# A ViT block on one core: v of the last two steps ahead of both steps' gates, and gate turns between convolution blocks

## The chip, the cores and the metric

The kernel runs on one core of a Trainium2 chip. The metric is the device time in microseconds, the median of three runs. Instructions run on TensorE (PE), the vector engine (DVE), ScalarE (ACT), GpSimd (POOL) and SyncE (SP, which only issues DMAs); each works through its own queue in order and waits on semaphores.

## What is computed

64 images of 96 x 96 are cut into 36 patches each and embedded (D = 192, with a class token, so 37 tokens). Then a Hyena block and a tree-shaped feed-forward block follow, each on a layer norm and added to its input. The part that matters here, from the reference:

```python
z = (u @ W_lin.T + b_lin).transpose(0, 2, 1)
z = jax.lax.conv_general_dilated(z, conv_w, window_strides=(1,), padding=[(K - 1, K - 1)], feature_group_count=z.shape[1], dimension_numbers=('NCH', 'OIH', 'NCH'))[..., :L] + conv_b[None, :, None]
xs = [z[:, i * d:(i + 1) * d] for i in range(ORDER)]
v = z[:, ORDER * d:] + u.transpose(0, 2, 1)
...
for i in range(ORDER):
    v = v + jax.nn.softmax(xs[i], axis=1) * _fft_conv(h[i][None], v, Bmat[i])
v = v.transpose(0, 2, 1)
return v + v @ W_out.T + b_out
```

`xs` give the two gates (a softmax over channels), `v` is what is convolved along the 37 tokens, once for each of two orders. The second convolution needs the result of the first.

## The kernel before, in words

**Tiles and steps.** The 2304 patch rows lie in 19 tiles of 126 rows, in five steps: tiles 0 to 3, 4 to 7, 8 to 11, 12 to 15, 16 to 18. Two tiles are a pair and hold seven images. The 576 channels of z (and 21 for the tree) are five chunks of 128: chunks 0 to 2 hold the gates, 3 and 4 hold v.

**An event** is one step and one chunk. PE projects it (`in_project`, 504 columns, 288 in the last step), ACT applies the last tap of the short convolution on its way from PSUM (`last_tap`), DVE the two others (`first_taps`), POOL mends two positions of each image (`position_0`). The events' order is an order written out by hand, a double loop over (g, c), and every engine runs the same loop: in slot (g, c) it handles the event, then the transposes and other work that tables assign to that slot. Before, step g's chunks come in order 0 to 4, but in the last step 3, 4, 0, 1, 2 (`order`).

**From z to tokens.** PE turns a tile's gates (`turn_gates`, three transposes) and its v (`turn_v`). DVE takes the gates' maxima (`maxima`), ACT the exponentials (`exponentials`), DVE the reciprocals (`inverse_sums`), POOL scales (`softmax_scale`; the last three tiles on DVE). DVE adds u to v (`v_tokens`) into a staging slot. Tile t's slot was that of tile t - 4, so `slot_free` waits until that pair has been written to memory; tiles 12 to 15 and 18 have slots of their own.

**Through DRAM.** The convolution wants images side by side with tokens on partitions. SP writes staged tiles to DRAM (`to_memory`, `write_pair`) and reads them back in the new order (`from_memory`, `read_pair`, three DMAs for each lot of images) into the buffer VG. Tiles 0 to 9 travel as whole rows, v and gates together. From tile 10 on (`SPLIT`) v and gates travel apart. The gates of tiles 12 to 15 are written and read by POOL, all else by SP.

**The convolution.** 16 blocks (2 orders of 8 channel blocks), each of 16 matmul instructions, one PSUM bank a block, eight banks in turn. DVE gates each block (`gating`: product with the gate, then the sum with v). The first six blocks are gated in two parts: images 0 to 41 first, then, once all gates are in, images 42 to 63. Block 8 takes block 0's bank and block 0's result, so it waits for both parts of block 0. Two calls of matmuls whose result is not used (`warm_up`) stand after the last block and one ahead of the first. Then PE turns v back (`v_turn`), projects it (`project`), and the tree follows.

## Time and profile before

| | before |
|---|---|
| median of three runs | 187.22 us (186.69 to 188.89) |
| the profiled execution, its own time | 187.22 us |
| its span (first to last instruction) | 184.8 us |
| TensorE clock granted, mean | 0.98 of full |
| busy, of the span: PE, DVE, ACT, POOL | 167.0, 127.9, 77.8, 54.7 us |
| DMA | 26.88 MB, 145 GB/s over the span |

Times in the rows are microseconds from the span's start. `L1201` is line 1201 of the kernel. A timeline row gives start, duration, engine, line, operation, output and inputs, count, and in brackets the idle time before and what ended it. What lies between the span and the time of the run is start and end of the execution, 2.4 us.

### The profile page before, as it was taken

What the parts mean: (1) busy time and instruction counts of PE and PEld (TensorE: products, weight loads), DVE (VectorE), ACT (ScalarE), POOL (GpSimd) and SP (SyncE); (2) the same over time, 40 slices, a digit from 0 to 9 for tenths busy, and PEclk for the clock granted to TensorE, in tenths of its full rate; (3) what the DMA queues carried; (4) which work ended last, traced back from release to release, by engine and by line L of the source; (5) the groups of instructions that cost most, each with busy time, mean ns of one, the idle gap of its engine ahead of it and who ended that gap; (6) DMA issues with size and microseconds to landing.
All of it is one profiled execution on the core that took longest, in us unless ns stands there. A gap on an engine that the chain in (4) does not pass through costs nothing.

```text
span 184.8 us, 2956 instructions
## 1 busy us (share of the span) xinstructions
PE 167.0 (90%) x932; PEld 135.4 (73%) x932; DVE 127.9 (69%) x378; ACT 77.8 (42%) x212; POOL 54.7 (30%) x101
## 2 busy tenths in 40 slices
PE   6699969999999999999976769999999989969992
PEld 2599846775777767754545656999999778959991
DVE  4274725665688859867998955887997657867641
ACT  2100021237975596467592653000000078897431
POOL 7602020004103354336567492400000004335200
PEclk9999999999999999999999966999999999999999
DMA  6999768987771248424856978592000000000544
GB/s 198 344 386 404 279 142 184 174 163 198 208 240 45 65 153 245 127 36 149 228 135 206 219 219 253 165 181 52 0 5 0 0 0 2 4 0 0 119 140 150
DMA packets 19622, 26.88 MB, mean 145 GB/s; under 512 B 5370, under 2 KB 14562, under 8 KB 19275
## 3 DMA queue, kind: packets, MB, share of 16 engines
q1 hardware_dynamic: 18808, 24.59, 47.5%
q0 software_dynamic: 656, 1.73, 3.6%
q10 hardware_dynamic: 144, 0.39, 0.8%
q8 instruction: 7, 0.11, 0.3%
q14 instruction: 7, 0.06, 0.1%
HBM read 19.39 MB, written 7.31 MB: 145 GB/s over the span
## 4 chain that ended last, share of the span: by engine, by line
PE 72%; ACT 9%; DVE 7%; issue 4%; DMA 3%; POOL 2%; SPq 1%; DVEq 0%; ACTq 0%; POOLq 0%
PE bank L1201 18%; PE bank L1066 17%; PE bank L1100 16%; ACT zc L721 4%; DMA xbuf<-in_xT 3%; PE bank L1261 3%; PE bank L1115 3%; PE bank L1235 3%; PE bank L1236 2%; PE bank L1260 2%; PE bank L1050 2%; DVE zc L811 2%; DVE nmax L819 1%; ACT stage L681 1%; DVE zc L814 1%
## 5 line engine op out<-in xcount | busy, mean ns | idle before, releaser
L1201 PEld LDWEIGHTS bank<-VG,toep_sb 111*111 111x111 f32 x256 | 31.6, 181 | 2.3 <-issue 1.4
L1201 PE MATMUL bank<-VG,toep_sb 111*111 111x128 f32 (+1 forms) x256 | 32.6, 292 | 0.0
L721 ACT COPY zc<-bank 64x144 f32<-64x144 f32 (+1 forms) x51 | 13.3, 262 | 35.9 <-PE bank L1222 34.8
L1100 PE MATMUL bank<-uTA,wlinA_sb 128*128 128x504 f32 (+5 forms) x50 | 23.7, 556 | 1.0 <-ACT uTB L647 0.7
L662 ACT ACTIVATE zc<-bank,convw_sb 128x504 f32<-128x504 f32 (+5 forms) x25 | 18.2, 734 | 14.5 <-PE bank L1100 14.5
L1100 PE MATMUL bank<-uTB,wlinB_sb 128*128 128x504 f32 (+5 forms) x50 | 23.4, 549 | 0.0
L811 DVE SCALAR_TENSOR_TENSOR zc<-bank,convw_sb,zc 128x490 f32<-128x490 f32 (+3 forms) x25 | 16.9, 678 | 8.2 <-ACT zc L662 8.2
L1066 PE MATMUL bank<-wproj_sb,VG 128*127 128x192 f32 x120 | 21.0, 327 | 0.5 <-DVE h L771 0.4
L1066 PEld LDWEIGHTS bank<-wproj_sb,VG 128*127 128x127 f32 x120 | 19.6, 189 | 2.3 <-issue 2.3
L1066 PE MATMUL bank<-wproj_sb,xbuf 128*127 128x192 f32 x108 | 19.6, 331 | 1.6 <-DMA wproj_sb<-in_wproj 0.8
L1066 PEld LDWEIGHTS bank<-wproj_sb,xbuf 128*127 128x127 f32 x108 | 17.7, 191 | 3.8 <-issue 1.5
L599 POOL TENSOR_SCALAR stage<-stage,rsum 127x192 f32<-127x192 f32 x24 | 18.1, 768 | 6.7 <-DVE rsum L831 6.7
L814 DVE SCALAR_TENSOR_TENSOR zc<-bank,convw_sb,zc 128x476 f32<-128x476 f32 (+3 forms) x25 | 16.8, 670 | 0.9
L681 ACT ACTIVATE stage<-bank,nmax 127x192 f32<-127x192 f32 x28 | 11.5, 418 | 13.1 <-DVE nmax L819 13.0
L1100 PEld LDWEIGHTS bank<-uTB,wlinB_sb 128*128 128x128 f32 (+1 forms) x50 | 9.1, 182 | 10.2 <-issue 9.6
L631 POOL TENSOR_SCALAR vareps<-mv 127x2 f32<-127x2 f32 (+1 forms) x10 | 2.4, 240 | 44.3 <-DVE mv L974 37.8
L771 DVE TENSOR_TENSOR zc<-bank,VG 111x512 f32<-111x512 f32 (+4 forms) x23 | 12.1, 524 | 4.1 <-PE bank L1201 3.9
L1115 PE MATMUL bank<-ident_sb,zc 128*127 128x128 f32 x57 | 10.4, 305 | 3.8 <-ACT stage L681 2.1
L771 DVE TENSOR_TENSOR h<-bank,h 127x384 f32<-127x384 f32 (+1 forms) x14 | 7.3, 527 | 9.4 <-PE bank L1236 6.3
L1115 PEld LDWEIGHTS bank<-ident_sb,zc 128*127 128x127 f32 x57 | 8.9, 211 | 6.3 <-issue 4.0
L610 POOL TENSOR_TENSOR zc<-zc,kz 128x28 f32<-128x28 f32 (+3 forms) x25 | 5.6, 233 | 26.3 <-DVE zc L811 26.3
L1235 PE MATMUL bank<-woutA_sb,zc 128*127 128x214 f32 x38 | 10.5, 358 | 2.9 <-ACT zc L721 1.6
(112 smaller groups left out, 276.7 us busy)
## 6 DMA issues: line engine op xcount, KB each, us to landing
VG<-in_xT SPq DMA_DIRECT2D x10, 381.0 KB, 8.3
xbuf<-in_xT SPq DMA_DIRECT2D x8, 381.0 KB, 16.3
token_rows<-stage SPq DMA_DIRECT2D x5, 567.0 KB
VG<-token_rows SPq DMA_DIRECT2D x15, 189.0 KB
toep_sb<-filter_rows SPq DMA_DIRECT2D x3, 660.8 KB
out_rows<-h SPq DMA_DIRECT2D x9, 189.0 KB
toep_sb<-filter_rows SPq DMA_DIRECT2D x3, 327.8 KB
strip_sb<-filter_rows SPq DMA_DIRECT2D x3, 327.8 KB
```

The source lines that it names most:

```text
L599: ins = nc.gpsimd.tensor_scalar(s, s, rsum[:, t, i:i + 1], None, ALU.mult)
L662: nc.scalar.activation(zc[0:m, g % 2, ch, cols], z_bank(n)[0:m, cols], ACT.Identity, bias=convw_sb[0:m, ch, 3:4], scale=convw_sb[0:m, ch, ...
L681: nc.scalar.activation(gates(t)[:, :, i, :], xs_bank(t)[0:ROWS, i * D:(i + 1) * D].rearrange("p (g d) -> p g d", g=GROUPS), ACT.Exp, bias= ...
L721: nc.scalar.copy(to, src[:, :, 1:]).then_inc(vT_copied, 1)
L771: return nc.vector.tensor_tensor(o, a, b, op)
L811: nc.vector.scalar_tensor_tensor(dst[:, :, 1:], src[:, :, 0:PATCHES - 1], convw_sb[0:m, ch, 1:2], dst[:, :, 1:], ALU.mult, ALU.add).then_i ...
L814: nc.vector.scalar_tensor_tensor(dst[:, :, 2:], src[:, :, 0:PATCHES - 2], convw_sb[0:m, ch, 0:1], dst[:, :, 2:], ALU.mult, ALU.add).then_i ...
L1066: ins = mm(tok_bank(t)[0:ROWS, 0:D], images(t)[:, c * ROWS:(c + 1) * ROWS], wproj_sb[:, c, :], start=(c == 0), stop=(c == KCH - 1))
L1100: ins = mm(z_bank(n)[0:m, cols], w[0:rows, c0:c0 + m], src[0:rows, g % 2, cols], start=a, stop=not a)
L1115: ins = nc.tensor.transpose(xs_bank(t)[0:ROWS, c * 128:(c + 1) * 128], zc[:, g % 2, c, rows_of(t)], ident_sb[:, :])
L1201: ins = mm(y_block(n)[:, :, j:j + wide], toep[i][:, d, :], V3[:, :, d:d + wide], start=True, stop=True)
L1235: mm(dst, vTA[s % 2][:, cols], woutA_sb[:, :], start=True, stop=False)
```

## The change

It reorders the events (`EVENTS`): for the last two steps chunks 3 and 4 (v) of both come first, then chunks 0 to 2 (gates) of both. Tables assign turns, exponentials, sums and v tokens to slots. v of tiles 8 and 9 is turned in slot (3, 0), of 10 to 15 in the three slots after, of 16 to 18 in (3, 4); the gates of tiles 12, 13 and 14 in (4, 2) to (4, 4), and those of tiles 15 to 18 between halves of the first two convolution blocks (`BETWEEN`). The wait for v's readings moves to just after the turn of tile 15. v and gates travel apart from tile 8 on, all on SP: v of 8 to 11, 12 to 15, 16 to 18, then gates of 8 to 11, of 12 and 13, of 14 and 15, of 16 to 18. POOL issues no DMA there and takes over the memsets of vTB from DVE. One warm-up call ahead of the convolution goes, and one of two behind it. Tiles 16 and 17 get slots in the buffer of wproj. The normalisations of tiles 16 to 18 and their rsqrt come a few slots earlier. The other edits follow from this (bank order, semaphore counts).

```diff
-SPLIT = 3 * BATCH - 2
+SPLIT = 2 * BATCH
...
+        SPARE = STEPS[-2][0]
         spare = xflat[0:ROWS, 0:(BATCH + 1) * ROW].rearrange("p (t d) -> p t d", t=BATCH + 1)
+        spare_w = wproj_sb[0:ROWS].rearrange("p a b -> p (a b)")[:, 0:2 * ROW].rearrange("p (t d) -> p t d", t=2)
...
-        WARM_START, WARM_MOVE = 2, 1
+        WARM_START = 2
...
+        EVENTS = ([(g, c) for g in range(LAST - 1) for c in range(len(ZCH))]
+                  + [(g, c) for g in (LAST - 1, LAST) for c in (3, 4)] + [(g, c) for g in (LAST - 1, LAST) for c in range(3)])
+
+        GATES_AT = {(g + 1, c): [STEPS[g][k] for k in ks] for g in range(LAST - 1) for c, ks in ((1, [0]), (2, [1]), (3, [2, 3]))}
+        GATES_AT.update({(LAST, 2): [12], (LAST, 3): [13], (LAST, 4): [14]})
+        GATES_AT.update({(LAST + 1, c): [15 + c] for c in range(4)})
+        V_AT = {at_: ts for at_, ts in GATES_AT.items() if at_[0] < LAST - 1}
+        V_AT.update({(LAST - 1, c): [8 + 2 * c, 9 + 2 * c] for c in range(4)})
+        V_AT[LAST - 1, 4] = STEPS[LAST]
+        EXPS_AT = {at_: ts for at_, ts in GATES_AT.items() if at_[0] < LAST - 1}
+        EXPS_AT.update({(LAST - 1, c + 1): GATES_AT[LAST - 1, c] for c in (1, 2, 3)})
+        EXPS_AT.update({(LAST, 3): [12], (LAST, 4): [13], (LAST + 1, 0): [14, 15], (LAST + 1, 1): [16], (LAST + 1, 2): [17], (LAST + 1, 3): [18]})
+        SUMS_AT = {(g, c + 1): ts for (g, c), ts in GATES_AT.items() if g < LAST}
+        SUMS_AT.update({(LAST, 3): [12], (LAST, 4): [13], (LAST + 1, 0): [14], (LAST + 1, 1): [15], (LAST + 1, 2): [16],
+                        (LAST + 1, 3): [17], (LAST + 1, 4): [18]})
...
-            return pairs_of(g)[c - 2:c - 1] if g < len(STEPS) and c >= 2 else []
+        def turned_at(g, c):
+
+            if g >= LAST - 1:
+                return pairs_of(LAST) if (g, c) == (LAST - 1, 0) else []
+            return pairs_of(g + 1)[c - 2:c - 1] if c >= 2 else []
+
+        def normalised_at(g, c):
+            if (g, c) == (LAST - 2, 4):
+                return STEPS[LAST]
+            return at(g + 1, 2 * c - 2) + at(g + 1, 2 * c - 1) if c and g < LAST - 1 else []
...
 
-            if t == TILES - 1:
-                return spare[:, BATCH:BATCH + 1]
-            return (spare if t // BATCH == LAST - 1 else stage)[0:ROWS, t % BATCH:t % BATCH + n]
+            if t >= SPARE:
+                m = (0, 1, 2, 3, 0, 1, 4)[t - SPARE]
+                return (spare_w if DVE_SCALES <= t < DVE_SCALES + 2 else spare)[:, m:m + n]
+            return stage[0:ROWS, t % BATCH:t % BATCH + n]
...
-        Y_BANKS = [0, 1, 4, 5, 7, 2, 3, 6]
+        Y_BANKS = [1, 2, 5, 4, 0, 7, 3, 6]
...
-            split, image = SPLIT // 2 * PAIR_IMAGES, DVE_SCALES // 2 * PAIR_IMAGES
-            sp.wait_ge(vtok_ready, SPLIT + 2)
-            to_memory(sp, v_rows, SPLIT, 2, 0, v_written[2])
-            read_pair(sp, SPLIT // 2 - 1)
+            image = [t // 2 * PAIR_IMAGES for t in (SPLIT, SPARE, SPARE + 2, DVE_SCALES)] + [IMAGES]
+            sp.wait_ge(vtok_ready, SPARE)
+            to_memory(sp, v_rows, SPLIT, BATCH, 0, v_written[0])
+            sp.wait_ge(v_written[0], 16)
+            from_memory(sp, v_rows, image[0], 2 * PAIR_IMAGES, 0, v_in)
             sp.wait_ge(vtok_ready, DVE_SCALES)
-            to_memory(sp, v_rows, SPLIT + 2, BATCH, 0, v_written[0])
-            sp.wait_ge(v_written[2], 16)
-            from_memory(sp, v_rows, split, PAIR_IMAGES, 0, v_in)
+            to_memory(sp, v_rows, SPARE, BATCH, 0, v_written[1])
             sp.wait_ge(vtok_ready, TILES)
-            to_memory(sp, v_rows, DVE_SCALES, 2, 0, v_written[1])
-            to_memory(sp, v_rows, TILES - 1, 1, 0, v_written[1])
-            sp.wait_ge(gate_ready, SPLIT + 2)
-            to_memory(sp, gate_rows, SPLIT, 2, D, g_written[2])
-            sp.wait_ge(v_written[0], 16)
-            from_memory(sp, v_rows, image - 2 * PAIR_IMAGES, 2 * PAIR_IMAGES, 0, v_in)
-            sp.wait_ge(v_written[1], 16 * 2)
-            from_memory(sp, v_rows, image, IMAGES - image, 0, v_in)
+            to_memory(sp, v_rows, DVE_SCALES, 2, 0, v_written[2])
+            to_memory(sp, v_rows, TILES - 1, 1, 0, v_written[2])
+            sp.wait_ge(v_written[1], 16)
+            from_memory(sp, v_rows, image[1], 2 * PAIR_IMAGES, 0, v_in)
+            sp.wait_ge(v_written[2], 16 * 2)
+            from_memory(sp, v_rows, image[3], IMAGES - image[3], 0, v_in)
+            sp.wait_ge(gate_ready, SPARE)
+            to_memory(sp, gate_rows, SPLIT, BATCH, D, g_written[0])
+            sp.wait_ge(g_written[0], 16)
+            from_memory(sp, gate_rows, image[0], 2 * PAIR_IMAGES, 1, g_mid)
+            sp.wait_ge(gate_ready, SPARE + 2)
+            to_memory(sp, gate_rows, SPARE, 2, D, g_written[1])
+            sp.wait_ge(g_written[1], 16)
+            from_memory(sp, gate_rows, image[1], PAIR_IMAGES, 1, g_in)
+            sp.wait_ge(gate_ready, DVE_SCALES)
+            to_memory(sp, gate_rows, SPARE + 2, 2, D, g_written[2])
+            sp.wait_ge(gate_last, TILES - DVE_SCALES)
+            to_memory(sp, gate_rows, DVE_SCALES, 2, D, g_written[3])
+            to_memory(sp, gate_rows, TILES - 1, 1, D, g_written[3])
             sp.wait_ge(g_written[2], 16)
-            from_memory(sp, gate_rows, split, PAIR_IMAGES, 1, g_mid)
-            sp.wait_ge(gate_last, TILES - DVE_SCALES)
-            to_memory(sp, gate_rows, DVE_SCALES, 2, D, g_written[1])
-            to_memory(sp, gate_rows, TILES - 1, 1, D, g_written[1])
-            sp.wait_ge(g_written[1], 16 * 2)
-            from_memory(sp, gate_rows, image, IMAGES - image, 1, g_in)
+            from_memory(sp, gate_rows, image[2], PAIR_IMAGES, 1, g_in)
+            sp.wait_ge(g_written[3], 16 * 2)
+            from_memory(sp, gate_rows, image[3], IMAGES - image[3], 1, g_in)
...
             pool.wait_ge(gate_ready, DVE_SCALES)
-            to_memory(pool, gate_rows, SPLIT + 2, BATCH, D, g_written[0])
-            pool.wait_ge(g_written[0], 16)
-            from_memory(pool, gate_rows, (SPLIT + 2) // 2 * PAIR_IMAGES, 2 * PAIR_IMAGES, 1, pool_in)
+            for k in range(2):
+                nc.gpsimd.memset(vTB[k][64:128, :], 0.0).then_inc(vTB_ready, 1)
+            pool.wait_ge(vTB_ready, 2)
+            for k in range(2):
+                nc.gpsimd.memset(vTB[k][64:65, :], 1.0).then_inc(vTB_ready, 1)
...
+                if s >= 2 and ch in (0, 3):
+
+                    act.wait_ge(xs_ready if ch == 0 else v_ready, STEPS[s - 1][0])
...
-                    for t in at(g + 1, 2 * c - 2) + at(g + 1, 2 * c - 1) if c else []:
...
+                    for t in normalised_at(g, c):
...
+                    if g < LAST:
+                        for t in SUMS_AT.get((g, c), []):
+                            inverse_sums(t)
+                    for t in GATES_AT.get((g, c), []):
+                        maxima(t)
...
+                    for t in V_AT.get((g, c), []):
+                        v_tokens(t)
...
-            for k in range(2):
-                nc.vector.memset(vTB[k][64:128, :], 0.0).then_inc(wout_ready, 1)
-            dve.wait_ge(wout_ready, 4)
-            for k in range(2):
-                nc.vector.memset(vTB[k][64:65, :], 1.0).then_inc(wout_ready, 1)
...
-            dve.wait_ge(pool_in, 16 * GROUPS)
-            dve.wait_ge(g_in, 16 * GROUPS)
+            dve.wait_ge(g_in, 16 * GROUPS * 3)
...
-                    if (g, c) == (LAST, len(ZCH) - 1):
-                        node_sums()
...
-            warm_up(WARM_MOVE, rewarm)
-            pe.wait_ge(pairs_in, PAIRS_IN)
-            pe.wait_ge(v_in, 16 * GROUPS * 3)
+            node_sums()
+
+            BETWEEN = {(0, 0): [15], (0, 4): [16], (1, 0): [17], (1, 4): [18]}
             n = 0
             for i in range(ORDERS):
                 pe.wait_ge(toep_made, GROUPS * (3 if i else 1))
                 for k in range(NBLK):
-                    if n == 4:
+                    if n in (2, 3, 4):
+
+                        pe.wait_ge(zc_ready, len(EVENTS) - 4 + n - 1)
...
                     for j in range(BLK):
+                        for t in BETWEEN.get((n, j), []):
+                            turn_gates(t)
+                        if n == 0 and j == 0:
+                            pe.wait_ge(vtok_ready, TILES)
+                            pe.wait_ge(pairs_in, PAIRS_IN)
+                            pe.wait_ge(v_in, 16 * GROUPS * V_READS)
...
-            warm_up(2, rewarm, into=Y_BANKS[0])
+            warm_up(1, rewarm, into=Y_BANKS[0])
 
             pe.wait_ge(v_added, n)
-            pe.wait_ge(wout_ready, 6)
+            pe.wait_ge(wout_ready, 2)
+            pe.wait_ge(vTB_ready, 4)
...
```

## Rows read from the trace of the kernel before

**Rows 1.** The page, busy time of each engine and its share of the span.
```profile
PE 167.0 (90%) x932; PEld 135.4 (73%) x932; DVE 127.9 (69%) x378; ACT 77.8 (42%) x212; POOL 54.7 (30%) x101
```
**Rows 2.** The chain that ended last: start, duration, engine, tile, line, count.
```profile
87.30 0.33 PE bank L1115 x3
...
90.50 1.70 PE bank L1100 x4
...
111.70 1.71 PE bank L1050 x2
113.41 32.48 PE bank L1201 x256
145.88 1.72 PE bank L1050 x4
147.60 0.40 PE bank L1222 x4
```
**Rows 3.** Timeline of TensorE's weight loads, 110.5 to 116, where the convolution starts.
```profile
113.22 2.95 PEld L1201 LDWEIGHTS bank<-VG,toep_sb 111*111 111x111 f32 x19 [1.40 <-issue]
```
**Rows 4.** Timeline of SP, 82 to 126: a write (L390), then its reading (L402).
```profile
89.00 0.31 SPq L390 DMA_DIRECT2D token_rows<-stage  x1
92.91 1.19 SPq L402 DMA_DIRECT2D VG<-token_rows  x3
...
99.42 1.19 SPq L402 DMA_DIRECT2D VG<-token_rows  x3
101.03 0.32 SPq L390 DMA_DIRECT2D v_rows<-xbuf  x1
...
103.65 0.47 SPq L390 DMA_DIRECT2D v_rows<-stage  x1
...
106.36 4.19 SPq L402 DMA_DIRECT2D VG<-v_rows  x6
...
119.31 1.21 SPq L402 DMA_DIRECT2D VG<-gate_rows  x3
```
**Rows 5.** Timeline of DVE, 74 to 122: taps, normalisation, maxima, v tokens.
```profile
86.39 0.71 DVE L814 SCALAR_TENSOR_TENSOR zc<-bank,convw_sb,zc 128x476 f32<-128x476 f32 x1
...
91.19 0.38 DVE L797 TENSOR_SCALAR u<-h,mv,rstd 127x192 f32<-127x192 f32 x1
...
93.83 1.16 DVE L819 TENSOR_REDUCE nmax<-bank 127x2 f32<-127x384 f32 x2
...
94.99 0.35 DVE L771 TENSOR_TENSOR stage<-bank,u 127x192 f32<-127x192 f32 x1
...
102.34 0.35 DVE L771 TENSOR_TENSOR xbuf<-bank,u 127x192 f32<-127x192 f32 x1
```
**Rows 6.** Timeline of POOL, 60 to 126: scalings of tiles 6 and 7, gate DMAs.
```profile
85.96 3.01 POOL L599 TENSOR_SCALAR stage<-stage,rsum 127x192 f32<-127x192 f32 x4
...
111.50 0.94 POOL L390 DMA_DIRECT2D gate_rows<-xbuf  x1 [0.30 <-POOL xbuf L599]
117.52 2.26 POOL L402 DMA_DIRECT2D VG<-gate_rows  x3 [5.09 <-DMA gate_rows<-xbuf]
```
**Rows 7.** Timeline of DVE, 119 to 152: first late gating; products of blocks 12, 13.
```profile
127.27 0.34 DVE L771 TENSOR_TENSOR zc<-bank,VG 111x176 f32<-111x176 f32 x1 [0.20 <-DMA VG<-gate_rows]
...
139.95 0.69 DVE L771 TENSOR_TENSOR zc<-bank,VG 111x512 f32<-111x512 f32 x1 [0.57 <-PE bank L1201]
...
141.94 0.69 DVE L771 TENSOR_TENSOR zc<-bank,VG 111x512 f32<-111x512 f32 x1 [0.57 <-PE bank L1201]
```
**Rows 8.** Windows: stretch, length, PE, PEld, DVE, ACT, POOL busy, PE clock, DMA share, GB/s.
```profile
99.50:107.50 8.00, 5.22 (x32) 4.26 (x31) 6.76 (x23) 3.90 (x15) 4.38 (x10) 1.00 0.77 205
107.65:114.48 6.83, 5.41 (x17) 3.75 (x18) 3.57 (x12) 2.62 (x13) 4.12 (x6) 0.50 0.76 201
```
**Rows 9.** Timeline of DVE, 119 to 152: last gating and the copies of turned v.
```profile
147.14 0.46 DVE L771 TENSOR_TENSOR toep_sb<-VG,zc 111x288 f32<-111x288 f32 x1
148.02 0.99 DVE L959 COPY zc<-bank 64x144 f32<-64x144 f32 x3 [0.43 <-PE bank L1222]
```

More of the change, by code:

```diff
@@ L243, in build @@
         v_written = [sem(f"v_written{k}") for k in range(3)]
-        g_written = [sem(f"g_written{k}") for k in range(3)]
+        g_written = [sem(f"g_written{k}") for k in range(4)]
         v_in, g_in = sem("v_in"), sem("g_in")
-        pool_in = sem("pool_in")
         g_mid = sem("g_mid")
+        vTB_ready = sem("vTB_ready")
         part_gated, part_added = sem("part_gated"), sem("part_added")
@@ L301, in pairs_of, with event @@
             return list(range(STEPS[g][0] // 2, STEPS[g][-1] // 2 + 1))
-        def order(g, k):
-            return (k + 3) % len(ZCH) if g == LAST else k
+        def event(g, c):
+            return EVENTS[len(ZCH) * g + c]
+        GATES_IN = [max(n for n, (s, ch) in enumerate(EVENTS) if s == g and ch <= 2) + 1 for g in range(LAST + 1)]
+        V_IN = [max(n for n, (s, ch) in enumerate(EVENTS) if s == g and ch >= 3) + 1 for g in range(LAST + 1)]
         def projected(ch):
@@ L604, in position_0 @@
                 n = len(ZCH) * g + c
-                ch, (cols, imgs) = order(g, c), columns(g)
+                s, ch = event(g, c)
+                cols, imgs = columns(s)
                 m = ZCH[ch][1]
@@ L698, in _ @@
                         last_tap(g, c)
-                    for p in turned_in(g + 1, c):
+                    for p in turned_at(g, c):
                         u_evac(p)
@@ L702, in _ @@
                         blocks(n)
-                    for t in back(g - 1, c - 1 if len(STEPS) - 2 <= g < len(STEPS) else c):
+                    for t in EXPS_AT.get((g, c), []):
                         exponentials(t)
@@ L801, in first_taps @@
                 n = len(ZCH) * g + c
-                ch, (cols, imgs) = order(g, c), columns(g)
+                s, ch = event(g, c)
+                cols, imgs = columns(s)
                 m = ZCH[ch][1]
-                dst = zc[0:m, g % 2, ch, 1:cols.stop].rearrange("p (b l) -> p b l", l=PATCHES)
+                dst = zc[0:m, s % 2, ch, 1:cols.stop].rearrange("p (b l) -> p b l", l=PATCHES)
                 src = z_bank(n)[0:m, 1:cols.stop].rearrange("p (b l) -> p b l", l=PATCHES)
@@ L1088, in in_project @@
                 n = len(ZCH) * g + c
-                (c0, _), (cols, _) = ZCH[order(g, c)], columns(g)
-                m = projected(order(g, c))
+                s, ch = event(g, c)
+                (c0, _), (cols, _) = ZCH[ch], columns(s)
+                m = projected(ch)
                 if n == len(ZCH) - 1:
                     pe.wait_ge(w_centred, 4)
-                pe.wait_ge(uT_copied, 2 * (pairs_of(g)[-1] + 1))
+                pe.wait_ge(uT_copied, 2 * (pairs_of(s)[-1] + 1))
                 if n == THREE:
@@ L1099, in in_project @@
                 for w, src, rows, a in ((wlinA_sb, uTA, 128, True), (wlinB_sb, uTB, 128, False)):
-                    ins = mm(z_bank(n)[0:m, cols], w[0:rows, c0:c0 + m], src[0:rows, g % 2, cols], start=a, stop=not a)
+                    ins = mm(z_bank(n)[0:m, cols], w[0:rows, c0:c0 + m], src[0:rows, s % 2, cols], start=a, stop=not a)
                 ins.then_inc(z_ready, 1)
@@ L1158, in _ @@
                 turn(p, u_ready, uT_ready, uT_copied)
-            for g in range(len(STEPS) + 1):
+            for g in range(len(STEPS)):
                 for c in range(len(ZCH)):
```

83 lines of the change are left out of this document (37 added, 46 removed).

## Prediction, made before the changed kernel had run

> **What bounds the kernel now.** I read the page first: TensorE is busy for nine tenths of the span [rows 1], so a change pays where TensorE waits or where its stages are strung together. The chain of waits then shows the stretch that the diff touches: one warm-up call, the 256 matmul instructions of the convolution without a gap from 113.4 to 145.9, two more warm-up calls, and the first turn of v at 147.6 [rows 2]. The reader should see that the convolution is one solid block, so its start, a hole in it, or what follows its last block are all that can move the end.
>
> What sets its start: the weight loads of TensorE were idle for 1.4 us ahead of 113.22, although the warm-up before them was still running [rows 3]. In program order only the wait for v's readings stands there. So the late thing is v, whose last token copy ran at 102.34 [rows 5], 10.5 us earlier. The rest is the way through DRAM, which SyncE's queue (SP) carries [rows 4].
>
> What the clock did: over 99.5 to 107.5 TensorE was busy 5.2 of 8 us, and after that its clock was granted at half, 1.2 GHz, until 114.5 [rows 8]. The warm-up and the first matmuls of the convolution lay in that.
>
> What comes second is the gates. The vector engine (DVE) could multiply images 42 to 63 only from 127.27, when the last gates landed [rows 7]. Block 8 of the convolution needs the bank of block 0, so it could not start before 127.27 + 0.34 (product) + as much for the sum = 128.0. Convolution blocks follow each other every 1.98 us [rows 7], so block 8 was due at 145.9 - 8 x 1.98 = 130.0. The gates had 2 us to spare. That is the limit of what an earlier start alone can bring.
>
> **The change, part by part.**
>
> *The v chain (tiles 8 to 18).* DVE now reaches the copy of tile 10 sooner. Counting back from the taps at 86.39, which were the second half of the first event of step 3 [rows 5], the event before ended near 85.2. Then come three normalisations (1.0), the taps of a 504-wide event (1.4), tokens 8 and 9 (0.7), another 504-wide event (1.4), held some 0.25 behind ScalarE, which first copies both last u pairs, and one maximum (0.46): 90.4. But tile 10 takes the staging slot of tile 6, whose writing to DRAM was issued at 89.00 and back at 92.91 [rows 4], because GpSimd finished scaling at 88.97 [rows 6]. Before, DVE came there at 94.99 and never felt it [rows 5]. Now it stalls 2.9 us, until about 93.3 (GpSimd starts its scaling 0.4 later, behind the three normalisations), with everything behind it on DVE, and TensorE's next turn of v waits too. From there DVE alone sets the pace: tokens 10 to 18 9 x 0.35 = 3.15, two 288-wide events 2 x 0.8 to 1.0, one 504-wide 2 x 0.71, three maxima 1.4, reciprocals 0.25 [rows 5]: 8.2 us, so 101.5; with small waits for TensorE I take 102.0. That is only 0.7 before the 102.7 of now.
>
> *The way of v.* From last token to convolution start was 10.5 us. SP was not free for the last v writings until 103.65, 0.96 us after the token [rows 4, 5], because it was issuing readings; in the new order it is. So v lands at 102.0 + 10.5 - 1.0 = 111.6. Bounds: 110.6 if the gate writing that no longer runs among them had cost it 1 us, 113 if v's more numerous readings (36 images instead of 29) cost it that.
>
> *Warm-up and clock.* TensorE's queue between 101 and 109 holds one 504-wide projection (1.7), four 288-wide ones (1.7 x 288 / 504 = 1.0 each), three or four gate turns (0.33) and a few small products [rows 2], some 7 of 8 us. So the clock should hold and the convolution starts at 111.6 at full speed, without the call that took 1.7. Unhindered it would reach block 8 at 111.6 + 15.9 + 1.3 (four gate turns) = 128.8 and end at 144.7.
>
> *The gates' way.* Now all of it is on SP, in order, after v. Before, four tiles' gates went by GpSimd [rows 6], beside SP's. SP ended its v readings 2.7 us before the convolution started [rows 3, 4], so it is free at 108.9. Then come: write tiles 8 to 11, wait, read; write 12 and 13, wait, read; write 14 to 18, wait, read twice. Three round trips strung together, and each of the writings stands right behind readings in the same queue. The price of one such trip: the writing issued at 101.03 right behind a reading was back at 106.36, 5.3 us; the one at 89.00, with no reading right ahead, took 3.9 [rows 4]. GpSimd's writing of these same four tiles, beside SP's readings, took 6.0 from issue to its next instruction [rows 6], so 5.3 is not the top. I take 5.3 for the first two, being issued without air like the former, and 4.4, the middle, for the third, behind a smaller reading. Issuing three readings takes 1.25. The last six readings (15 images) take 2.5 to issue and I add 3.3 to land, 0.6 over the 2.7 of v's. Sum: 108.9 + 5.3 + 1.25 + 5.3 + 1.25 + 4.4 + 5.8 = 132.2. Check against the row: SP's last three readings of now were issued at 119.31 and DVE went on at 127.27 [rows 4, 7], 8.0 us, while sharing with GpSimd's; 5.8 is not cautious.
>
> *The hole.* Block 8 can start at 132.2 + 0.7 = 132.9 instead of 128.8: TensorE stands still for 4.1 us. The eight blocks left take 15.9: 148.8.
>
> *The clock after the hole.* In the trace the clock fell after a stretch 65% busy, and came back 3.8 us after steady work began at 110.7 [rows 2, 8], which is 1.9 us of work lost. A hole of 4 us is emptier than that stretch; I add 1.9: 150.7. The Trainium skill (TensorE: Matmul & The Clock Gate, The HAM clock gate) says that the default state is the throttled one and activity releases it; by that the loss after the hole is certain, and this trace agrees with its two levels.
>
> *DVE and GpSimd's small parts.* The memsets go to GpSimd, idle there; DVE stood ready for the gates at 127.27 [rows 7], so the 2 us or so that it saves bring nothing. DVE's own gate scalings end near 116.5 against 115.9, hidden behind SP's chain (its third writing is due only near 122). The blocks take their banks in another order, which costs nothing.
>
> *The tail.* One of two warm-up calls (0.86 each [rows 2]) goes. The turn of v may then follow the first part of the last gating by some 0.85. But the first projection also waits for DVE's three copies, which start after the last gating: it ended at 147.6 and they began at 148.02 [rows 9], so 0.42 earlier at most. Gain: 0.45, bounds 0 and 0.86.
>
> Sum, against the profiled execution (span 184.8; its time is 187.22, the median too): +4.8 (150.7 against 145.9) - 0.45 = +4.35, so 191.5.
>
> **The rivals.**
>
> *A. The trips are quiet ones (faster).* For it: a writing with air before it took 3.9 [rows 4], and less traffic is under way at once than before. With 4.1, 3.4 and 3.4 for the trips and 5.0 at the end the gates land at 127.3 or, with v at 110.6, at 126.3. Then nothing stops block 8, the convolution ends at 143.7 and the time is 187.2 - 2.1 - 0.45 = 184.7. It decides from gates landed before 127. Against: every writing has a reading right ahead. The Trainium skill (DMA: Bandwidth & Descriptors, Issuing engines are not separate DMA queues) says that DMAs of several issuing engines run on the same 16 engines, so that spreading them saves issue time only; by this, giving up GpSimd's share costs little and A would hold. What it leaves untouched are the round trips that SP now waits out one by one.
>
> *B. Half and half (no change).* Trips of 4.4, 4.4 and 3.9: gates at 129.9, hole 1.8 us, too short for the clock to fall; end 146.5, +0.6 - 0.45: 187.4. With v at 111.6 and quiet trips it is 185.8. For: those trips lie within the rows' bounds; against: the same as for A.
>
> *C. The forecast, and the stall of tile 10 costs more.* The hole of 2.9 us near 91 to 93 could drop the clock already there, and each us of delay of v shifts SP's whole chain: with 1.5 more, 193.
>
> **Numbers.** Forecast with the hole and a fallen clock 0.52, its own range 189.2 to 193; C beyond 193 0.05; B 0.25; A 0.18. The range 185.2 to 193 leaves out about 2 in 10. Faster by over 1% (what a measurement of this kernel can tell) 0.18, within 1% 0.25, slower 0.57.
>
> **What would show it.** Right: DVE idle ahead of the copy of tile 10 until about 93, last token near 102, convolution from about 111.6 at full clock, three waits of SP for gate writings, TensorE idle some 4 us ahead of block 8, clock at half after it. Wrong: SP's waits of 3.5, the last late gating before 128, no hole; or a convolution that does not start before 113.

## The result, and the profile after

| | before | after |
|---|---|---|
| median | 187.34 us (186.69 to 188.89, 4 runs) | 193.66 us (191.87 to 195.38, 4 runs) |
| ratio to before | | 1.024 (1.013 to 1.035) |
| the profiled execution, its span | 187.22, 184.8 us | 195.04, 192.8 us |
| TensorE clock granted, mean | 0.98 | 0.97 |
| last token of v copied, ended | 102.7 | 102.0 |
| the convolution starts (timeline) | 113.3 | 112.7 |
| last gates in, first late gating | 127.3 | 135.6 |
| TensorE idle ahead of block 8 | none | 5.35 us |
| the convolution ends | 145.9 | 154.4 |

The kernel became slower by 1.3 to 3.5%. The profiled execution of after is one of its two longer ones (the shorter two took 191.87 and 192.29 us, and the ratio goes by them), so it is some 3 us longer than those. A variant below (extra warm-up calls) that leaves everything up to block 7 as it is was profiled at 192.05 us, with the same order of events and the gates in at 134.76: neither the order nor most of the hole hangs on that one execution. Nearly all of the loss lies inside the convolution: it ends 8.5 us later, the span is 8.0 us longer. The page shows it in two parts, the busy times (before: [rows 1]) and the chain that ended last by engine.

Page of after: busy time, and the chain by engine.
```profile
PE 167.6 (87%) x928; PEld 137.2 (71%) x928; DVE 125.7 (65%) x374; ACT 78.1 (40%) x212; POOL 53.5 (28%) x101
...
PE 53%; DMA 22%; ACT 7%; SPq 6%; DVE 5%; issue 3%; POOL 2%; DVEq 0%; ACTq 0%; POOLq 0%
```
Page of before: the chain by engine.
```profile
PE 72%; ACT 9%; DVE 7%; issue 4%; DMA 3%; POOL 2%; SPq 1%; DVEq 0%; ACTq 0%; POOLq 0%
```
TensorE is busy for the same time as before (167.6 and 167.0), in a longer span. In the chain that ended last TensorE had 72% before, and DMA 3%. Now DMA has 22%. The chain itself, in order of time (start, duration, what; "DMA" is a transfer under way, "SPq" is SP issuing), answers to [rows 2]:

Chain of after, from the writing of tiles 6 and 7 to the end of the convolution.
```profile
89.24 4.02 DMA token_rows<-stage
...
94.51 5.54 DMA v_rows<-stage
...
101.41 4.63 DMA v_rows<-xbuf
...
109.00 5.64 DMA gate_rows<-stage
...
116.00 6.64 DMA gate_rows<-xbuf
...
125.79 4.45 DMA gate_rows<-xbuf
...
131.11 4.46 DMA VG<-gate_rows
136.57 17.89 PE bank L1239 x128
```
From 89.2 to 135.6 no computing engine holds a piece of it: it is six writings one after the other, the issuing of the readings between them, and the last reading. That is what a single queue does that waits for each of its writings before it issues the next. Behind the last reading DVE gates for 0.7 us, and block 8 starts.

Timeline of SP in after (L412 writes, L424 reads), answering to [rows 4].
```profile
100.07 1.29 SPq L424 DMA_DIRECT2D VG<-v_rows  x3
101.41 0.46 SPq L412 DMA_DIRECT2D v_rows<-xbuf  x1
...
106.05 2.91 SPq L424 DMA_DIRECT2D VG<-v_rows  x6
109.00 0.41 SPq L412 DMA_DIRECT2D gate_rows<-stage  x1
114.67 1.29 SPq L424 DMA_DIRECT2D VG<-gate_rows  x3
116.00 0.80 SPq L412 DMA_DIRECT2D gate_rows<-xbuf  x1
122.66 2.16 SPq L424 DMA_DIRECT2D VG<-gate_rows  x3
124.86 0.41 SPq L412 DMA_DIRECT2D gate_rows<-xbuf  x1
...
128.96 2.56 SPq L424 DMA_DIRECT2D VG<-gate_rows  x6
```
A gap between a write and its read is a round trip: 5.7, 6.7 and 4.1 us for the gates. The reading at 128.96 was in by 135.59, and there DVE and then TensorE went on:

Timeline of DVE in after: the stall at tile 10, the last token, the last gates scaled (L941), the first late gating (answering to [rows 5, 7]).
```profile
93.35 0.18 DVE L864 COPY scores<-bank 127x21 f32<-127x21 f32 x1 [2.64 <-DMA token_rows<-stage]
...
101.67 0.35 DVE L809 TENSOR_TENSOR xbuf<-bank,u 127x192 f32<-127x192 f32 x1
...
120.18 0.61 DVE L941 TENSOR_SCALAR xbuf<-xbuf,rsum 127x192 f32<-127x192 f32 x2
...
135.59 0.34 DVE L809 TENSOR_TENSOR zc<-bank,VG 111x176 f32<-111x176 f32 x1 [7.26 <-DMA VG<-gate_rows]
```
Timeline of TensorE in after: start of the convolution, its part without turns up to the end of block 7, blocks 8 to 15 (answering to [rows 2]).
```profile
112.68 1.32 PE L1239 MATMUL bank<-VG,toep_sb 111*111 111x128 f32 x8 [2.58 <-DMA VG<-v_rows]
...
118.23 12.98 PE L1239 MATMUL bank<-VG,toep_sb 111*111 111x128 f32 x104
136.56 17.89 PE L1239 MATMUL bank<-VG,toep_sb 111*111 111x128 f32 x128 [5.35 <-DVE zc L809]
```
Windows of after (columns as in [rows 8]).
```profile
101.00:109.00 8.00, 6.90 (x31) 4.81 (x31) 6.87 (x16) 3.89 (x11) 3.94 (x9) 1.00 0.70 165
...
114.00:116.00 2.00, 2.00 (x11) 2.00 (x11) 0.63 (x2) 0.73 (x4) 0.53 (x1) 0.50 0.05 15
...
131.00:135.00 4.00, 0.21 (x2) 0.01 (x1) 0.00 (x0) 0.00 (x0) 0.00 (x0) 0.86 0.67 157
...
137.00:140.00 3.00, 3.00 (x17) 3.00 (x15) 2.86 (x9) 0.00 (x0) 0.00 (x0) 0.50 0.00 0
```
The clock is granted at half (1.2 GHz) twice: soon after the convolution's start, behind an idle stretch of 2.58 us, and from within the hole of 5.35 us on. Blocks 8 to 15 then take 17.9 us instead of the 15.9 that eight blocks cost before.

### The profile page after: what moved, and what is told of

The parts are those of the page before. It is cut to its first block, busy times and chain, and to the rows that moved or that the text cites. A ratio compares the mean times of both kernels' runs of the same rounds, so it can differ in the third digit from the quotient of the medians.

```text
span 192.8 us, 2953 instructions
## 1 busy us (share of the span) xinstructions
PE 167.6 (87%) x928; PEld 137.2 (71%) x928; DVE 125.7 (65%) x374; ACT 78.1 (40%) x212; POOL 53.5 (28%) x101
## 4 chain that ended last, share of the span: by engine, by line
PE 53%; DMA 22%; ACT 7%; SPq 6%; DVE 5%; issue 3%; POOL 2%; DVEq 0%; ACTq 0%; POOLq 0%
PE bank L1099 17%; PE bank L1134 12%; PE bank L1239 9%; DMA gate_rows<-xbuf 6%; SPq L424 5%; DMA xbuf<-in_xT 3%; ACT zc L759 3%; PE bank L1300 3%; DMA gate_rows<-stage 3%; DMA v_rows<-stage 3%; PE bank L1274 3%; DMA v_rows<-xbuf 2%; DMA VG<-gate_rows 2%; DMA token_rows<-stage 2%; PE bank L1275 2%
## 5 line engine op out<-in xcount | busy, mean ns | idle before, releaser
L1239 PE MATMUL bank<-VG,toep_sb 111*111 111x128 f32 (+1 forms) x256 | 35.3, 303 | 7.9 <-DVE zc L809 5.3
L1239 PEld LDWEIGHTS bank<-VG,toep_sb 111*111 111x111 f32 x256 | 33.8, 192 | 9.0 <-issue 8.3
L1099 PE MATMUL bank<-wproj_sb,xbuf 128*127 128x192 f32 x108 | 20.6, 343 | 0.8 <-DMA xbuf<-in_xT 0.6
L1099 PEld LDWEIGHTS bank<-wproj_sb,xbuf 128*127 128x127 f32 x108 | 18.5, 199 | 3.2 <-issue 1.5
L721 ACT ACTIVATE stage<-bank,nmax 127x192 f32<-127x192 f32 x24 | 9.8, 417 | 14.4 <-DVE nmax L858 14.4
L858 DVE TENSOR_REDUCE nmax<-bank 127x2 f32<-127x384 f32 x19 | 10.1, 545 | 5.5 <-PE bank L1149 5.4
```

The source lines that it names most:

```text
L721: nc.scalar.activation(gates(t)[:, :, i, :], xs_bank(t)[0:ROWS, i * D:(i + 1) * D].rearrange("p (g d) -> p g d", g=GROUPS), ACT.Exp, bias= ...
L858: nc.vector.tensor_reduce(nmax[:, t, :], xs_bank(t)[0:ROWS, 0:2 * D].rearrange("p (a d) -> p a d", a=2), AX_X, ALU.max, negate=True).then_ ...
L1099: ins = mm(tok_bank(t)[0:ROWS, 0:D], images(t)[:, c * ROWS:(c + 1) * ROWS], wproj_sb[:, c, :], start=(c == 0), stop=(c == KCH - 1))
L1239: ins = mm(y_block(n)[:, :, j:j + wide], toep[i][:, d, :], V3[:, :, d:d + wide], start=True, stop=True)
```

## The experiments

Two theories were put against each other first. Theory 1: the time is lost because SP waits for each gate writing before it issues the next. The rival: it is lost because SP now carries what GpSimd carried, or because DVE's stall at tile 10 makes everything late. Each variant's ratio goes by the kernel before, measured beside it on the same chip; the first four, which alter the changed kernel, were measured together.

**The writings issued first.** Same transfers, same queue, same bytes. Only the order changes: two waits, each with its reading, move behind the next writing.
```diff
 to_memory(sp, gate_rows, SPLIT, BATCH, D, g_written[0])
-sp.wait_ge(g_written[0], 16)
-from_memory(sp, gate_rows, image[0], 2 * PAIR_IMAGES, 1, g_mid)
 sp.wait_ge(gate_ready, SPARE + 2)
 to_memory(sp, gate_rows, SPARE, 2, D, g_written[1])
-sp.wait_ge(g_written[1], 16)
-from_memory(sp, gate_rows, image[1], PAIR_IMAGES, 1, g_in)
+sp.wait_ge(g_written[0], 16)
+from_memory(sp, gate_rows, image[0], 2 * PAIR_IMAGES, 1, g_mid)
 sp.wait_ge(gate_ready, DVE_SCALES)
 to_memory(sp, gate_rows, SPARE + 2, 2, D, g_written[2])
+sp.wait_ge(g_written[1], 16)
+from_memory(sp, gate_rows, image[1], PAIR_IMAGES, 1, g_in)
```


> The changed kernel, all gates still on SP and the same transfers; only the order on SP differs: each writing is issued before SP waits for the one before it (write 8 to 11, write 12 and 13, wait and read 8 to 11, write 14 and 15, wait and read 12 and 13, write 16 to 18, wait and read the rest). Theory 1 (round trips in series): the last gates land 4 to 6 us earlier, 130 to 131, the hole shrinks to about 1 us, 186 to 188. Rival (it is the single queue, or the full DMA engines, not the waiting): landed at 134 to 135, 190 to 192.

Measured: 189.27 us, ratio to before 1.0066 (1.0005 to 1.0128). Timeline of SP in this variant, from the end of the v readings:
```profile
107.75 1.48 SPq L412 DMA_DIRECT2D gate_rows<-stage  x1
112.67 0.31 SPq L412 DMA_DIRECT2D gate_rows<-xbuf  x1
113.31 1.67 SPq L424 DMA_DIRECT2D VG<-gate_rows  x3
115.64 0.65 SPq L412 DMA_DIRECT2D gate_rows<-xbuf  x1
116.61 2.07 SPq L424 DMA_DIRECT2D VG<-gate_rows  x3
118.72 1.04 SPq L412 DMA_DIRECT2D gate_rows<-wproj_sb  x1
119.80 0.51 SPq L412 DMA_DIRECT2D gate_rows<-xbuf  x1
122.20 5.23 SPq L424 DMA_DIRECT2D VG<-gate_rows  x6
```
The last gates' writings leave at 118.7 and 119.8 instead of 125.3 and 125.8, soon after the last gate is scaled (118.0). First late gating, then blocks 8 to 15, in this variant:
```profile
130.35 0.34 DVE L809 TENSOR_TENSOR zc<-bank,VG 111x176 f32<-111x176 f32 x1 [3.24 <-DMA VG<-gate_rows]
```
```profile
131.32 17.53 PE L1239 MATMUL bank<-VG,toep_sb 111*111 111x128 f32 x128 [2.97 <-DVE zc L809]
```
The gates are in at 130.35 instead of 135.59, or 4.4 us earlier if the variant with extra warm-up calls (134.76), whose order on SP is that of after, is taken for comparison. Beside after (1.024), some seven tenths of the loss are gone with one order of waits, by the middles of two intervals that nearly touch (1.0128 and 1.0132). Theory 1 is shown for the larger part of the loss. What is left is a hole of 2.97 us.

**GpSimd carries the gates of tiles 12 to 15 again**, as before; SP keeps the others.
```diff
+pool.wait_ge(gate_ready, DVE_SCALES)
+to_memory(pool, gate_rows, SPARE, BATCH, D, g_written[1])
+pool.wait_ge(g_written[1], 16)
+from_memory(pool, gate_rows, SPARE // 2 * PAIR_IMAGES, 2 * PAIR_IMAGES, 1, pool_in)
...
```


> The changed kernel, but the gates of tiles 12 to 15 go by GpSimd again (one writing, three readings), beside SP's queue. Theory 1 (three round trips strung together on SP make the gates late, at 135.6 in the profile of the changed kernel): SP writes tiles 16 to 18 at 120.9 and reads them from 124.3, GpSimd writes at 117 and reads from 123; the last gates are in at 130 to 132, the hole of 5.35 us ahead of block 8 shrinks to at most 1 us, no half clock behind it, the convolution ends at 148 and the time is 186 to 188. Rival (the DMA engines themselves are full, whoever issues): the gates land at 134 or later and the time stays above 190. Second rival (the stall of DVE at tile 10 is what costs): hardly any change, 191 to 192.

Measured: 193.35 us, ratio 1.029 (1.020 to 1.039): nothing gained. That is a miss; by my theory one strung trip less should have brought the gates in earlier. The numbers are those that the rival had put down, by which the DMA engines are full whoever issues. But that rival does not fit the variant above, where the same transfers, all on one queue, landed at least 4.4 us earlier. Timeline of GpSimd in this variant:
```profile
118.04 0.94 POOL L413 DMA_DIRECT2D gate_rows<-xbuf  x1 [0.30 <-POOL xbuf L621]
...
125.38 2.25 POOL L425 DMA_DIRECT2D VG<-gate_rows  x3 [6.40 <-DMA gate_rows<-xbuf]
```
The same write stood at 111.50 before [rows 6]. The gates of tiles 12 to 15 are scaled 6.5 us later in the new order of events, and GpSimd can't write what isn't there. Chain of this variant: SP's last writing and its reading.
```profile
120.54 6.80 DMA gate_rows<-xbuf
...
128.15 7.54 DMA VG<-gate_rows
```
SP's last writing left 5.3 us earlier than in after, and the chain ahead of it is DVE's late scaling of the last gates, no longer a strung trip. But it took 6.8 us and its reading another 7.5, beside GpSimd's, and DVE went on at 135.77, against 135.59 in after. (This execution was 2.0 us behind after already at the copy of tile 10, so from there it is 1.8 us quicker; the four executions, 192.0 to 194.8, show none of it.) The expectation had both writings at about these times; what it had too short were the last writing and reading. So two things make the gates late, the strung trips and the later scaling, and this edit removes only one. That the two queues' traffic made the last transfers so long is likely, but not shown.

**v tokens added in place in u**, so that no staging slot is waited for:
```diff
-return staged(t)[:, 0, 0:D].rearrange("p (g d) -> p g d", g=GROUPS)
+return u[:, t % USLOTS].rearrange("p (g d) -> p g d", g=GROUPS)
...
-slot_free(dve, t)
+if t < SPLIT:
+    slot_free(dve, t)
```


> The changed kernel, but v of tiles 8 to 18 is added in place in the buffer u and written to memory from there, so that the copy of tile 10 waits for no staging slot. The gates stay in their slots. Theory: the 2.64 us stall of DVE goes, the last token comes at 99 instead of 101.9, the convolution starts at 110 instead of 112.7, and as SP's chain of gates is only moved, the gates land at 133 and the hole stays at 5 us: 189 to 190. Rival 1 (the gates' chain is bound by something else than its start): convolution starts at 110, the hole grows by as much, the time stays at 192. Rival 2 (TensorE becomes the pace of that stretch): last token only 1 us earlier, 191.

Measured: 193.47 us, ratio 1.028 (1.018 to 1.037): the gain of 2 to 3 us that was expected didn't come. DVE's stall is gone and the last token ended at 99.6 instead of 102.0, but the writing of tiles 12 to 15 still waited for that of 8 to 11 and for its reading (it left at 101.84, where after has 101.41). The convolution started at 111.63, against 111.2 to 113.5 in the four executions that keep the stall and the same order of v on SP. So in this kernel the stall of tile 10 costs next to nothing; the way behind it was the bound.

**Six extra warm-up calls ahead of block 7**, so that TensorE isn't idle before block 8:
```diff
+if n == 7:
+    warm_up(6, rewarm, into=Y_BANKS[7])
```


> The changed kernel with six extra matmul calls (5.2 us at full clock, result not used) ahead of block 7, so that TensorE works through most of the hole and block 8 follows block 7 at once. The gates land as before. Theory 3 (the fallen clock after the hole costs of its own): the clock stays full, blocks 8 to 15 take 15.9 instead of 17.9 us, time 1.5 to 2 us less, 190 to 190.5. Rival (only the waiting counts): the same 192.

Measured: 193.11 us, ratio 1.028 (1.018 to 1.038). Timeline of DVE (first late gating) and of TensorE (blocks 8 to 15).
```profile
134.76 0.34 DVE L809 TENSOR_TENSOR zc<-bank,VG 111x176 f32<-111x176 f32 x1 [7.41 <-DMA VG<-gate_rows]
```
```profile
135.73 16.13 PE L1241 MATMUL bank<-VG,toep_sb 111*111 111x128 f32 x128 [0.34 <-DVE zc L809]
```
At full clock the eight blocks take 16.1 us, where after needs 17.9. So the fallen clock cost 1.8 us in that trace (the same blocks took 17.5 to 18.7 us in the other executions with a hole of about 3 us or more). Of that nothing can be seen in the median, whose interval is a full 1% either way; as a gain of the whole kernel it is inconclusive.

**The part alone, in the kernel before**: GpSimd's write and read of tiles 12 to 15 moved to SP, nothing else.
```diff
+sp.wait_ge(gate_ready, DVE_SCALES)
+to_memory(sp, gate_rows, SPLIT + 2, BATCH, D, g_written[0])
+sp.wait_ge(g_written[0], 16)
+from_memory(sp, gate_rows, (SPLIT + 2) // 2 * PAIR_IMAGES, 2 * PAIR_IMAGES, 1, pool_in)
...
-pool.wait_ge(gate_ready, DVE_SCALES)
-to_memory(pool, gate_rows, SPLIT + 2, BATCH, D, g_written[0])
-pool.wait_ge(g_written[0], 16)
-from_memory(pool, gate_rows, (SPLIT + 2) // 2 * PAIR_IMAGES, 2 * PAIR_IMAGES, 1, pool_in)
```


> The kernel before, with one part of the change alone: the gates of tiles 12 to 15 are written and read by SP instead of GpSimd, after SP's reading of the gates of tiles 10 and 11 and ahead of the last tiles' gates. Theory 1 (each write, wait, read on one queue delays what stands behind it): SP's writing of tiles 12 to 15 at 112, back at 117, read until 118.5, the last tiles' gates written at 118.5 instead of 115.9 and read at 122 instead of 119.3; but GpSimd's slow reading (8.6 us from issue to landing) is gone, so the last gates land at 127 to 128.5, block 8 is due at 130, and the time stays within 1% of the kernel before. If a strung trip alone were enough for the loss: gates after 130, 189 or more.

Measured: 188.75 us, ratio 0.996 (0.991 to 1.002). TensorE and DVE in this variant (two timelines):
```profile
114.58 32.62 PE L1201 MATMUL bank<-VG,toep_sb 111*111 111x128 f32 x256
```
```profile
129.67 0.34 DVE L771 TENSOR_TENSOR zc<-bank,VG 111x176 f32<-111x176 f32 x1 [1.28 <-DMA VG<-gate_rows]
```
Gates 2.4 us later, convolution unbroken: the reserve of 2 us, and the 1.3 us by which this one began later (113.25 before in the same view), took it up. Moving these DMAs to SP costs nothing that can be measured here, where it strings only one trip more onto the queue.

**All gate turns ahead of the convolution**, beside the writings issued first (`BETWEEN` gone):
```diff
-BETWEEN = {(0, 0): [15], (0, 4): [16], (1, 0): [17], (1, 4): [18]}
+for t in (15, 16, 17, 18):
+    turn_gates(t)
...
-for t in BETWEEN.get((n, j), []):
-    turn_gates(t)
```


> The changed kernel with the order on SP of e3_writes_first, and the gate turns of tiles 15 to 18 all ahead of the convolution, not between its blocks. Theory 4 (once the trips are not strung, the gates' landing follows the last scaled gate by 11 to 12 us, and the turns that wait behind v's readings delay that gate from 115.9 to 118 to 121): last gate scaled at 116 to 117, landed at 127.5 to 129, convolution from 113.5, block 8 due at 129.5, no hole, 186 to 187.5, as the kernel before. Rival (the landing is bound by the DMA work alone): gates at 130, hole of 1 to 3 us, 188.5 to 190.

Measured: 188.9 us, ratio 1.0043 (0.9999 to 1.0086), as good as with turns between the blocks (1.0066). The 256 matmul instructions run from 115.63 to 148.9 without a hole; with the turns between the blocks they ran from 111.2 to 148.9 with one. The convolution starts later by about what it no longer loses, so the interleaving as such is worth nothing here.

Then the three edits that had shown something were put together, and taken apart again.

**All writings first, v in u**: the edits of "writings issued first" and of "v in place", and v of tiles 12 to 15 written before SP waits for v of 8 to 11:
```diff
 to_memory(sp, v_rows, SPLIT, BATCH, 0, v_written[0])
-sp.wait_ge(v_written[0], 16)
-from_memory(sp, v_rows, image[0], 2 * PAIR_IMAGES, 0, v_in)
 sp.wait_ge(vtok_ready, DVE_SCALES)
 to_memory(sp, v_rows, SPARE, BATCH, 0, v_written[1])
+sp.wait_ge(v_written[0], 16)
+from_memory(sp, v_rows, image[0], 2 * PAIR_IMAGES, 0, v_in)
```


> The changed kernel with v added in place in u (no stall at tile 10), the order of gate writings of e3_writes_first, and the same order for v: the writing of tiles 12 to 15 goes ahead of the wait for that of 8 to 11. Gate turns stay between convolution blocks. Theory 5 (v is bound by its round trips strung together, not by its tokens: in e2_v_in_u the last token came 2.3 us earlier and the convolution started only 1.0 us earlier): convolution from 108.5 to 110 instead of 111.6, gates scaled 2 us earlier than in e3, landed at 128 to 129, hole of 1.5 us, 186.5 to 188. Rival (v's landing is bound by the bytes in the DMA queue): convolution from 111.5, 188.5 to 189.5.

Measured: 186.29 us, ratio 0.984 (0.975 to 0.994): 0.6 to 2.5% faster than before, the changed kernel's whole loss turned round. TensorE, then DVE, in this variant:
```profile
110.11 1.89 PE L1241 MATMUL bank<-VG,toep_sb 111*111 111x128 f32 x8 [2.58 <-DMA VG<-v_rows]
...
129.11 16.13 PE L1241 MATMUL bank<-VG,toep_sb 111*111 111x128 f32 x128 [0.45 <-DVE zc L810]
```
```profile
128.13 0.34 DVE L810 TENSOR_TENSOR zc<-bank,VG 111x176 f32<-111x176 f32 x1 [2.37 <-DMA VG<-gate_rows]
```
v is in 2.6 us earlier than in after, the gates 7.5 us, the hole is 0.45 us, and the clock holds behind it. Neither the order of writing nor v in u was tried in the kernel before. So it is not shown how much of this lead over it belongs to the new order of the work; those edits might speed up the kernel before as well.

**All writings first, v in u, and all gate turns ahead of the convolution.**
```diff
-BETWEEN = {(0, 0): [15], (0, 4): [16], (1, 0): [17], (1, 4): [18]}
+for t in (15, 16, 17, 18):
+    turn_gates(t)
...
-for t in BETWEEN.get((n, j), []):
-    turn_gates(t)
```


> As e10_all_first, with the gate turns of tiles 15 to 18 ahead of the convolution. If theories 4 and 5 hold: last gate scaled at 114, landed at 125.5 to 127, convolution from 111 to 112, no hole, ends 143.5 to 144.5, 184.5 to 186, which would beat the kernel before. If the interleaving of turns gains more than it costs: slower than e10_all_first.

Measured: 186.18 us, ratio 0.989 (0.981 to 0.997), the same within the intervals. Here too the interleaving brings nothing: the convolution runs unbroken from 112.63.

**All writings first, v in u, without the order of v's writings** (gate writings first, v in u, v strung as in after; against all writings first, v in u).
```diff
-sp.wait_ge(vtok_ready, DVE_SCALES)
-to_memory(sp, v_rows, SPARE, BATCH, 0, v_written[1])
 sp.wait_ge(v_written[0], 16)
 from_memory(sp, v_rows, image[0], 2 * PAIR_IMAGES, 0, v_in)
+sp.wait_ge(vtok_ready, DVE_SCALES)
+to_memory(sp, v_rows, SPARE, BATCH, 0, v_written[1])
```


> e10_all_first without its order for v: v in place in u (no stall at tile 10) and gate writings ahead of waits, but for v SP again waits for tiles 8 to 11 to be read before it writes 12 to 15. If the order of v's trips is what brought e10 forward: SP writes tiles 12 to 15 at 101.8 as in e2_v_in_u, convolution from 111 to 112, gates landed near 130, 188 to 189. If the removed stall alone did it: as e10_all_first, convolution from 110, 186.3.

Measured: 187.42 us, ratio 0.997 (0.991 to 1.003). TensorE in this variant:
```profile
112.46 2.02 PE L1241 MATMUL bank<-VG,toep_sb 111*111 111x128 f32 x8 [4.90 <-DMA VG<-v_rows]
```
The convolution starts 2.35 us later than with v's writings first (110.11), with the last token at 99.5 in both. The two intervals (0.975 to 0.994, 0.991 to 1.003) overlap a little, so this part of the gain is shown by the traces and is only likely in the times.

**All writings first, without v in u** (both orders first, the stall of tile 10 kept).
```diff
-return u[:, t % USLOTS].rearrange("p (g d) -> p g d", g=GROUPS)
+return staged(t)[:, 0, 0:D].rearrange("p (g d) -> p g d", g=GROUPS)
...
-if t < SPLIT:
-    slot_free(dve, t)
+slot_free(dve, t)
```


> e10_all_first with the stall of DVE at tile 10 left in (v in the staging slots again), both orders of writing ahead of waiting kept. If the order of trips is enough: convolution from 110 to 111, gates landed at 129 to 130, 187 to 188. If the stall counts as much: last token at 101.9, v landed at 112 as in the changed kernel, 188.5 to 189.5 as e3_writes_first.

Measured: 190.42 us, ratio 1.012 (1.001 to 1.024). Timeline of DVE and of TensorE:
```profile
93.95 0.18 DVE L864 COPY scores<-bank 127x21 f32<-127x21 f32 x1 [3.37 <-DMA token_rows<-stage]
...
131.73 0.34 DVE L809 TENSOR_TENSOR zc<-bank,VG 111x176 f32<-111x176 f32 x1 [3.91 <-DMA VG<-gate_rows]
```
```profile
132.70 18.00 PE L1239 MATMUL bank<-VG,toep_sb 111*111 111x128 f32 x128 [3.92 <-DVE zc L809]
```
The last token ended at 103.6 instead of 99.5, the gates were in 3.6 us later, and the hole with its half clock is back. The stall that cost nothing in after costs some 2.8% here (1.012 against 0.984, two intervals apart): what a wait costs depends on what is strung behind it. And with the stall kept, v's writings first brought nothing: the convolution started at 111.67, against 111.22 where only the gates' writings went first.

**All writings first, v in u, and three warm-up calls while TensorE waits for v.**
```diff
 if n == 0 and j == 0:
     pe.wait_ge(vtok_ready, TILES)
+    warm_up(3, rewarm, into=Y_BANKS[0])
```


> e10_all_first with three extra matmul calls (2.6 us, result not used) on TensorE while it waits for v's readings, so that the convolution starts at full clock and not at half. Expected: the first two convolution blocks with their gate turns take 5.3 us instead of 5.9 to 6.5, the last gates are scaled 1 us earlier; the gates' landing follows by up to 1 us; 185.5 to 186.3, at most 0.5% less than e10_all_first. Rival (the DMA work bounds the landing whatever the gates do): no change.

Measured: 185.97 us, ratio 0.988 (0.975 to 1.000), no gain over 0.984. In the profile, which is of the longest of the four executions (187.62 us), the convolution began at full clock, reached block 8 sooner, and there waited for the gates:
```profile
114.95 12.98 PE L1242 MATMUL bank<-VG,toep_sb 111*111 111x128 f32 x104
129.27 17.53 PE L1242 MATMUL bank<-VG,toep_sb 111*111 111x128 f32 x128 [1.34 <-DVE zc L810]
```
What was won at the start was waited away at block 8, and behind those 1.34 us the clock fell and cost 1.4 us more (17.53 against 16.13). That fall is not in every execution: one of the other three (184.26 us) had a mean granted clock of 1.0.

## Why the prediction came out as it did, point by point

The likeliest case was that of the forecast, and it is what happened: 191.5 forecast, 191.9 and 192.3 in the two executions that the ratio goes by. The median of all four, 193.66, lies above the 193 at which the range ended. It was not right in every step.

- *Stall of DVE at tile 10 until 93.3.* 2.64 us, until 93.35. Last token forecast for 102.0, ended at 102.0. That a longer stall shifts SP's whole chain (rival C) was not so in this kernel: without it the time stayed (ratio 1.028 against 1.024).
- *v landed and convolution started at 111.6.* 112.7, and 111.2, 111.5 and 113.5 in the executions of three variants whose way of v is the same: the 1.1 us lie within that scatter. The forecast counted from the last token. It left out that the writing of tiles 12 to 15 was strung behind the reading of 8 to 11 and left only at 101.41. With the stall that costs nothing visible; without it, 2.35 us.
- *"So the clock should hold and the convolution starts at 111.6 at full speed".* **This step failed.** TensorE was busy for 6.9 of 8 us from 101 to 109, about as forecast (5.22 of 8 before [rows 8]), and the clock did hold there. It fell at 113.4, behind the idle 2.58 us between the last gate turn and v. The step looked at the stretch before the wait and not at the wait itself. How long that wait is varies: two variants with the same work up to there waited 0.31 and 0.43 us and started at full clock, one waited 1.69 and the clock fell. It cost nothing in after, because block 7 still ended at 131.2, 4.4 us ahead of the gates.
- *Three strung trips and the last readings: gates in at 132.2.* Right in kind, too small by 3.4 us (2.6 in the execution of 192.05). Term by term: trips 5.7, 6.7 and 4.1 (forecast 5.3, 5.3, 4.4), the two readings between them 1.3 and 2.2 to issue (1.25 each), issue to landing of the last ones 6.6 (5.8), start 109.0 (108.9). The second trip with its reading holds 2.3 of the 3.4. The second trip was the term that was too small in every execution with this order on SP (6.7, and 6.8 and 6.6 in two variants), although it carries half as many tiles as the first, which took 5.7, 4.5 and 4.4. The price of 5.3 came from one writing, behind three readings; the cause of the longer second trip is open.
- *DVE's gate scalings end near 116.5.* **Missed by 4.3 us**: the last ended at 120.8. The turns of tiles 16 to 18 stand behind the wait for v in TensorE's queue, and partly ran at half clock. That is not all of it: with those turns ahead of the convolution the last scaling still ended at 118.5. In after it was hidden, as the forecast said, behind SP's third writing (124.86). It is one reason why undoing GpSimd's share alone brought nothing.
- *Hole 4.1 us, block 8 at 132.9.* 5.35 us, at 136.6, from the later gates. The 0.7 from first late gating to block 8 was 0.97.
- *Clock at half after the hole, 1.9 us.* Blocks 8 to 15 took 17.9, against 15.9 plus 1.9 forecast, and 16.1 when the hole was filled, so 1.8. Here the Trainium skill (TensorE: Matmul & The Clock Gate, The HAM clock gate), by which the throttled clock is TensorE's default and activity releases it, agrees with the trace.
- *Tail, gain 0.45.* 3.3 us from the last block to the first projection before, 2.9 after: 0.4.
- *Sum +4.35.* In the longer profiled execution +7.8: 3.4 of late gates and 0.3 at block 8 above the forecast make 8.5 at the end of the convolution, less 0.4 of tail.

Two small sums of the prediction are off without effect: 187.22 + 4.35 is 191.57, and its case of v at 111.6 with quiet trips comes to 185.6, not 185.8.

Rival A (quiet trips) and B needed trips of 3.4 to 4.4 us. The third was one, at 4.1; the first two were not. B also took a hole of 1.8 us for too short to drop the clock; behind idle stretches of 1.34 and 1.69 us it fell. Rival A rested in part on a page of the Trainium skill (DMA: Bandwidth & Descriptors, Issuing engines are not separate DMA queues), that spreading DMAs over engines saves issue time only. The variant of the kernel before, with all on SP, agrees: 0.996. What decided was the part that the rival itself had left untouched, the waits strung on one queue. With those undone, and the stall with them, the changed kernel comes out 0.6 to 2.5% ahead of the kernel before, at the side on which rival A had put it.

## What to carry to other kernels

When one queue carries chains of write, wait and read, issue every writing whose data is ready before waiting for the one ahead of it: here that alone brought the gates in 4.4 to 5.2 us earlier, with the same bytes on the same queue, and v 2.3 us earlier once DVE's stall was gone. Before a queue is given more work, count the round trips that it then waits out one by one. Look at the last producer too: its data came some 5 us later than before, so taking one trip off the queue could not help alone. A wait that costs nothing in one version can be the bound in the next, once what is strung behind it is gone.
